# GpSimd makes three or four of each sixteen products with C in place, in room taken from the packed dt rows

## The edit

The array xds, which held the 16 dt rows of each batch in columns of its own (four slices of 512), holds them in four partition ranges of one slice; a second slice takes the B and C rows. The room left is a third dBu buffer and a fourth hC buffer. For states 1, 4, 9 of each group in the first layer and 1, 3, 5, 9 in the second, VectorE scans into the hC buffer in place of the PSUM bank, and GpSimd multiplies that buffer with C in place, two steps later. All groups go round four hC buffers. ScalarE copies the projected rows in two pieces, dt_proj is loaded four times, the zero fill of the expert rows comes from another tile, and one ScalarE copy waits for it.

```diff
-        xds = sb("xds", [P, B, L])
+        xds = sb("xds", [P, 2, L])
+        extra = sb("extra", [P, 2 * 512])
+
+        def of_batch(b, rows):
+
+            return slice(P // B * b, P // B * b + rows)
...
-        dBu = [wk(4), wk(5)]
+        dBu = [wk(4), wk(5), extra[:, 0:512]]
...
-                nc.gpsimd.memset(dtwT[:, :], 0.0).then_inc(pad0, 1)
-                nc.gpsimd.memset(xds[:, :, :], 0.0).then_inc(pad0, 1)
+                nc.gpsimd.memset(wk(16), 0.0).then_inc(pad0, 1)
...
-                    nc.scalar.copy(xds[0:48, b, :], XD[0:48, :]).then_inc(xds_done, 1)
+                    nc.scalar.copy(xds[of_batch(b, 2 * NS), 1, :], XD[0:2 * NS, :])
+                    nc.scalar.copy(xds[of_batch(b, NR), 0, :], XD[2 * NS:48, :]).then_inc(xds_done, 1)
...
-            hC = [wk(6), wk(7), wk(8), wk(19)]
-            side.y_done = y_done
-
-            def paired(g):
-
-                return g >= side.PAIRS
+            hC = [wk(6), wk(7), wk(8), extra[:, 512:1024]]
+            side.y_done, side.zeroed = y_done, zeroed
...
+            POOL_STATES = ((1, 4, 9), (1, 3, 5, 9))
+
+            def by_pool(s):
+                return s % NS in POOL_STATES[across(s // NS)]
+
+            def pool_products(n):
+                return sum(by_pool(s) for s in range(n))
+
+            def dve_products(n):
+                return n - pool_products(n)
...
+                return i % 4
+
+            def when(g, i):
+
+                return max(i + (3 if by_pool(g * NS + i) else 1), when(g, i - 1) if i else Y_AT + 2)
...
-                    src = xds[P // 2:P, 0, :].unsqueeze(1).broadcast_to([P // 2, 2 * moes[k].tiles, D])
-                    sp.dma_start(xs_d[k].rearrange("(t p) d -> p t d", p=P // 2), src).then_inc(zeroed, 16)
+                    src = wk(16).unsqueeze(1).broadcast_to([P, moes[k].tiles, D])
+                    sp.dma_start(xs_d[k].rearrange("(t p) d -> p t d", p=P), src).then_inc(zeroed, 16)
...
-                    nc.tensor.matmul(YS[:, :], dtwT[:, g % NJ * P:(g % NJ + 1) * P], xds[:, g // NJ % B, :],
+                        pe.wait_ge(dt1_in, 32 * B)
+                    rows = of_batch(g // NJ % B, NR)
+                    nc.tensor.matmul(YS[:, :], dtwT[rows, g % NJ * P:(g % NJ + 1) * P], xds[rows, 0, :],
...
+                    if by_pool(g * NS + i):
+                        pe.wait_ge(pC_done, pool_products(g * NS + i + 1))
                     else:
-                        pe.wait_ge(hC_done, g * NS + u[0] + 1)
+                        pe.wait_ge(hC_done, dve_products(g * NS + i + 1))
...
-                    at_least(act, hC_done, s - 3)
+                    if s >= 4 and by_pool(s - 4):
+                        act.wait_ge(scan_done, s - 3)
+                    elif s >= 4:
+                        act.wait_ge(hC_done, dve_products(s - 3))
...
-                    at_least(pool, scan_done, s - 1)
-                    nc.gpsimd.tensor_tensor(dBu[i % 2], du[g % 2], Bb[:, i, :], ALU.mult).then_inc(dBu_done, 1)
+                    at_least(pool, scan_done, s - 2)
+                    nc.gpsimd.tensor_tensor(dBu[s % 3], du[g % 2], Bb[:, i, :], ALU.mult).then_inc(dBu_done, 1)
...
+                    if i >= 2 and by_pool(s - 2):
+                        if g % NJ == 0 and (i - 2) // 4 not in {a // 4 for a in range(i - 2) if by_pool(g * NS + a)}:
+                            pool.wait_ge(C_in[(i - 2) // 4], (vb + 1) * 16)
+                        pool.wait_ge(scan_done, s - 1)
+                        h = hC[ring(s - 2)]
+                        nc.gpsimd.tensor_tensor(h, h, Cb[:, i - 2, :], ALU.mult).then_inc(pC_done, 1)
...
+                if by_pool(s):
+                    return
...
+                hC_free(dve, s)
+                nc.vector.tensor_tensor(hC[ring(s)], H[i % 4][:, :], Cb[:, i, :], ALU.mult).then_inc(hC_done, 1)
+
+            def hC_free(dve, s):
                 was = next((s - d for d in range(1, min(s, NS) + 1) if ring(s - d) == ring(s)), None)
                 if was is not None:
-                    v, u = unit(was)
-                    if len(u) == 2 and was % NS == u[1]:
-                        dve.wait_ge(pool_added, pairs0[was // NS] + pairs[was // NS].index(u) + 1)
-                    else:
-                        dve.wait_ge(sum_done, sums0[was // NS] + v + 1)
-                if s == side.PAIRS * NS + 3:
-                    side.past(dve, "vtr_done", B * NJ)
-                nc.vector.tensor_tensor(hC[ring(s)], H[i % 4][:, :], Cb[:, i, :], ALU.mult).then_inc(hC_done, 1)
+                    dve.wait_ge(sum_done, was + 1)
...
-                    nc.vector.tensor_tensor_scan(H[i % 4][:, :], H[i % 4][:, :], dBu[i % 2], 0.0,
+                    if by_pool(s):
+                        hC_free(dve, s)
+                    nc.vector.tensor_tensor_scan(hC[ring(s)] if by_pool(s) else H[i % 4][:, :], H[i % 4][:, :], dBu[s % 3], 0.0,
                                                  ALU.mult, ALU.add).then_inc(scan_done, 1)
...
+                        if t0 == 0 and r == 1:
+                            act.wait_ge(self.zeroed, 32)
...
+            "x_proj": give(f"x_proj{k}", np.roll(a[p + "x_proj_w"].T, -16, axis=1)),
```

More of the change, by code:

```diff
@@ L246, in sync @@
                         sp.dma_start(t_sb[k][:, :], mix[k][t_d]).then_inc(late_in[k], 16)
-                sp.wait_ge(pad0, 4)
-                sp.dma_start(dtwT[0:NR, :], mix[0]["dt_proj"]).then_inc(late_in[0], 16)
+                for b in range(B):
+                    sp.dma_start(dtwT[of_batch(b, NR), :], mix[0]["dt_proj"]).then_inc(late_in[0], 16)
                 sp.dma_start(X[:, :, :], x.rearrange("(t p) d -> p t d", p=P)).then_inc(x_in, 16)
@@ L256, in sync @@
                     sp.wait_ge(xds_done, n + 1)
-                    sp.dma_start(bc_d[b + k * B], xds[NR:NR + 2 * NS, b, :]).then_inc(x1_out if k else bc_out[b], 16)
+                    sp.dma_start(bc_d[b + k * B], xds[of_batch(b, 2 * NS), 1, :]).then_inc(x1_out if k else bc_out[b], 16)
                     if k == 1:
-                        sp.dma_start(dt1_d[b], xds[0:NR, b, :]).then_inc(x1_out, 16)
+                        sp.dma_start(dt1_d[b], xds[of_batch(b, NR), 0, :]).then_inc(x1_out, 16)
             def tensor(pe, mid):
@@ L307, in tanh @@
                     nc.scalar.activation(cth[j % 2], cv[j % 2], ACT.Tanh).then_inc(th_done, 1)
-                act.wait_ge(pad0, 4)
+                act.wait_ge(pad0, 3)
                 act.wait_ge(chain, 4)
@@ L328, in scalar @@
                         for i in range(2):
-                            act.wait_ge(late_in[i], (64, 48)[i])
+                            act.wait_ge(late_in[i], (48 + 16 * B, 48)[i])
                             nc.scalar.activation(An[i][:, :, :], An[i][:, :, :], ACT.Exp).then_inc(expa, 1)
@@ L376, in free @@
                     eng.wait_ge(xp_done, 2 * B * NJ)
+                if name == "sp zeros":
+                    eng.wait_ge(pad0, 3)
                 if name == "sp W":
@@ L385, in free @@
                     eng.wait_ge(xds_done, B + 1)
-                    eng.wait_ge(late_in[0], 64)
+                    eng.wait_ge(late_in[0], 48 + 16 * B)
                 if name == "act":
@@ L402, in scan_stage @@
             dA_done, dBu_done, scan_done, hC_done = sem("s_dA_done"), sem("s_dBu_done"), sem("s_scan_done"), sem("s_hC_done")
-            sum_done, y_done, picked, pool_added, sq_done = (sem("s_" + a) for a in ("sum_done", "y_done", "picked", "pair_added", "square_done"))
+            sum_done, y_done, picked, pC_done, sq_done = (sem("s_" + a) for a in ("sum_done", "y_done", "picked", "pC_done", "square_done"))
             dt1_in, u1_in, zeroed = sem("s_dt1_in"), [sem(f"s_u1_in{b}") for b in range(B)], sem("s_zeroed")
-            PAIRED = False
@@ L407, in scan_stage @@
             ud_done = sem("s_ud_done")
             H, YS = bank[0:4], bank[4]
-            hC = [wk(6), wk(7), wk(8), wk(19)]
-            side.y_done = y_done
-            def paired(g):
-                return g >= side.PAIRS
+            hC = [wk(6), wk(7), wk(8), extra[:, 512:1024]]
+            side.y_done, side.zeroed = y_done, zeroed
             def across(g):
                 return g >= GROUPS // 2
-            single = [(i,) for i in range(NS)]
-            mixed = [u for q in range(0, NS, 4) for u in ((q, q + 1), (q + 2,), (q + 3,))]
@@ L422, in scan_stage @@
[L422 to L426, removed]
+            Y_AT = 1
+            POOL_STATES = ((1, 4, 9), (1, 3, 5, 9))
+            def by_pool(s):
+                return s % NS in POOL_STATES[across(s // NS)]
@@ L475, in loads @@
                         sp.wait_ge(dBu_done, g * NS + i + 1)
-                        sp.wait_ge(hC_done, g * NS + i + 1)
+                        sp.wait_ge(hC_done, dve_products(g * NS + i + 1))
+                        at_least(sp, pC_done, pool_products(g * NS + i + 1))
                         if vb < B - 1:
@@ L480, in loads @@
                     if g == 0 and i < 2:
+                        if i == 0:
```

(70 more changed lines are left out.)

## The program it belongs to

```python
delta = softplus(einsum('er,brl->bel', dt_proj_w, dt_lo) + dt_proj_b)
A = -exp(A_log)
def step(state, xs):
    d_t, B_t, C_t, u_t = xs
    dA = exp(d_t[..., None] * A)
    state = state * dA + (d_t * u_t)[..., None] * B_t[:, None, :]
    y_t = einsum('ben,bn->be', state, C_t)
    return state, y_t
...
x = x + mixer0(ctx, layernorm(x)); x = x + moe0(layernorm(x))
x = x + mixer1(ctx, layernorm(x)); x = x + moe1(layernorm(x))
```

## Baseline

| | |
|---|---|
| median of three runs | 2219.22 us (2208.6 to 2219.73) |
| profiled execution | 2219.78 us, its span 2218.0 us |
| TensorE busy | 1891.8 us (85%) |
| VectorE busy | 1382.2 us (62%) |
| GpSimd busy | 993.6 us (45%) |
| ScalarE busy | 859.7 us (39%) |
| dBu products on GpSimd (L630) | 512 of 1278 ns |
| scans on VectorE (L686) | 512 of 1220 ns |
| products with C on VectorE (L663) | 512 of 671 ns |

### Profiler output for the unedited kernel

One profiled execution on the slowest core, in us unless ns is written; L12 is line 12 of the kernel. 1 busy time (PEld: TensorE's weight loads), 2 busy tenths in 40 slices (PEclk: granted clock), 3 DMA queues, 4 the chain that ended last, 5 costly groups with the idle time before them and its releaser, 6 DMA issues. The chain is left out here.

```text
span 2218.0 us, 20008 instructions
## 1 busy us (share of the span) xinstructions
PE 1891.8 (85%) x5807; PEld 941.3 (42%) x5807; DVE 1382.2 (62%) x1893; ACT 859.7 (39%) x1388; POOL 993.6 (45%) x879
## 2 busy tenths in 40 slices
PE   8846778779688676799999963999999999999997
PEld 2212233334233443455555532555455555555553
DVE  6799998899889886798889887564211111011100
ACT  5746554546465445456565641110011111111111
POOL 0057766676667647566666664110741110111111
PEclk9978799899899689899999965899999999999998
DMA  5099300301302104767868705212656665666554
GB/s 195 29 307 198 152 10 10 152 14 47 127 39 101 70 24 171 286 238 269 326 230 331 274 29 197 74 57 87 235 163 175 182 177 172 171 188 177 175 155 150
DMA packets 102630, 341.71 MB, mean 154 GB/s; under 512 B 16944, under 2 KB 17968, under 8 KB 84480
## 3 DMA queue, kind: packets, MB, share of 16 engines
q1 hardware_dynamic: 89008, 312.09, 41.1%
q0 software_dynamic: 13520, 28.40, 5.8%
HBM read 276.53 MB, written 65.74 MB: 154 GB/s over the span
## 5 line engine op out<-in xcount | busy, mean ns | idle before, releaser
L630 POOL TENSOR_TENSOR work<-work,big 128x512 f32<-128x512 f32 x512 | 652.6, 1278 | 336.4 <-DVE bank L686 335.1
L686 DVE TENSOR_TENSOR_SCAN bank<-bank,work 128x512 f32<-128x512 f32 x512 | 624.5, 1220 | 92.4 <-ACT bank L588 63.6
L588 ACT ACTIVATE bank<-work,An 128x512 f32<-128x512 f32 x512 | 347.4, 690 | 297.0 <-DVE work L663 295.4
L529 PE MATMUL bank<-work,ident 128*128 128x512 f32 x512 | 302.7, 696 | 136.4 <-DVE work L663 111.0
L663 DVE TENSOR_TENSOR work<-bank,big 128x512 f32<-128x512 f32 x512 | 343.7, 671 | 4.4 <-PE bank L529 3.4
L1783 PE MATMUL bank<-Y,big 128*128 128x512 f32 x528 | 257.9, 592 | 0.0
L510 PE MATMUL bank<-ident,work 128*128 128x128 f32 x1024 | 177.1, 308 | 87.9 <-DVE work L663 87.8
L1621 POOL DMA_INDIRECT out_rows<-Y,meta x39 | 61.3, 1572 | 376.1 <-ACT Y L1293 260.2
L1316 DVE SCALAR_TENSOR_TENSOR work<-work,bank 128x352 f32<-128x352 f32 (+1 forms) x62 | 35.9, 579 | 307.2 <-ACT work L1306 307.2
L529 PEld LDWEIGHTS bank<-work,ident 128*128 128x128 f32 x512 | 93.8, 212 | 309.4 <-DVE work L663 233.1
L510 PEld LDWEIGHTS bank<-ident,work 128*128 128x128 f32 x1024 | 135.1, 157 | 190.6 <-DVE work L663 146.2
(11 more groups left out here) (256 smaller groups left out, 2405.1 us busy)
## 6 DMA issues: line engine op xcount, KB each, us to landing
big<-bc_d SPq DMA_DIRECT2D x64, 1024.0 KB, 6.7
work<-gate SPq DMA_DIRECT2D x39, 704.0 KB, 4.3
work<-up SPq DMA_DIRECT2D x39, 704.0 KB, 4.1
W<-gate SPq DMA_DIRECT2D x23, 1024.0 KB, 4.9
W<-up SPq DMA_DIRECT2D x23, 1024.0 KB, 4.9
W<-down SPq DMA_DIRECT2D x23, 1024.0 KB, 5.3
work<-down SPq DMA_DIRECT2D x39, 512.0 KB, 3.8
work<-xs_d SPq DMA_DIRECT2D x62, 256.0 KB, 4.9
```

The lines of the kernel that those rows point to most:

```text
L529: nc.tensor.matmul(YS[:, :], ident[:, :], hC[ring(g * NS + u[0])], start=v == 0, stop=v == len(units[g]) - 1).then_inc(sum_done, 1)
L588: nc.scalar.activation(H[i % 4][:, :], delta[g % 2], ACT.Exp, scale=An[vb // B][:, g % NJ, i:i + 1]).then_inc(dA_done, 1)
L630: nc.gpsimd.tensor_tensor(dBu[i % 2], du[g % 2], Bb[:, i, :], ALU.mult).then_inc(dBu_done, 1)
L686: nc.vector.tensor_tensor_scan(H[i % 4][:, :], H[i % 4][:, :], dBu[i % 2], 0.0, ALU.mult, ALU.add).then_inc(scan_done, 1)
```

## Expected

VectorE was taken to set the pace in most stretches of the 512 scan steps, TensorE to limit the second layer. 2219 - 22 (first layer) - 14 (second) = 2183 us, range 2155 to 2210 us, to hold 8 times in 10.

## Measured

Run time stayed within half a per cent, down by 0.43%.

The change took the median from 2216.69 us to 2206.82 us (19 runs each): a ratio of 0.9957, 95% interval 0.9946 to 0.9967, so 9.9 us less. 36 us less had been forecast.

What follows compares the result with a forecast made beforehand.

Steps and rivals of the forecast that it cites:

- VectorE is freed of 66 us at most: Both layers' scans: each product handed to GpSimd frees 0.59 us of VectorE, 28 us and 38 us, 66 us at most.
- of 28 us in the first layer only 6 would be lost, to bursts of GpSimd, so 22 gained: First layer: 48 products free 28 us; bursts of two GpSimd operations in one step take 6 us off, leaving 22.
- the strongest way to a slower kernel: GpSimd, in order, delivers dBu late at each product: up to 77 us; half gives 2258 us; slower by over 0.5%: 0.08.
- 14 of 38 us let through, because TensorE is nearly full: Second layer: TensorE 92.76 and 95.54 of 100 us busy at 1000 to 1200 us; VectorE's relief mostly becomes waits, 14 gained.
- The packing was to cost about nothing: Projections: eight more small copies, under 1 us each, and the zero fill from another tile cost about nothing.
- the third dBu buffer only to cover one burst: Scan steps: two GpSimd operations take 2.55 us against VectorE's 1.72; third buffer covers one burst, states 1, 3, 5 partly.
- the sign: Whole kernel: faster by over 0.5% given 0.77, within 0.5% 0.15, slower by over 0.5% 0.08.

## Afterwards

### Why the prediction was right in direction and wrong in size

**VectorE is freed of 66 us at most.** Its busy time fell by 64.7 us, but that this meets 66 is luck. The handover alone, everything else equal, took 49.7 us off, because VectorE's copies by predicate and gate operations grew longer beside a busier GpSimd. The other 15 us are the third dBu buffer's (16.2 us, mostly shorter copies) less 1.2 us for the rest of the change.

**The step that failed: of 28 us in the first layer only 6 would be lost, to bursts of GpSimd, so 22 gained.** The groups of the first layer took 589.6 us before and 585.3 after, a gain of 4.3, and 2.9 of it was lost at the start. With the handover undone alone they took 578.6, so the handover cost 6.7 us there. The prediction looked only at whether dBu would come late. It did not ask what a scan into a product buffer now has to wait for. In a PSUM bank a scan needs its bank free; in a product buffer it needs TensorE to have added up the product of four states before. In both layers that sum stands behind the end of the group before, the dt matmul and ScalarE's two reads of the one bank that all of them share; in the second TensorE's expert matmuls come between as well.

**The main cause.** The handover itself brought nothing: with it undone alone the kernel took 2203.6 us, against 2206.8 with it, where 36 us had been forecast for it. It took 49.7 us of busy time off VectorE and put 66.3 us of waits for a free product buffer on it, where before there were none. (The waits given here and below are told apart by when each scan's own dA and dBu were ready. The profile names TensorE for 48.5 us of the 66.3; for the others both inputs had been ready for over 1 us, and they vanish with one more buffer like the rest.) With one more buffer for the one state in each group that waited most, and the handover as it was, the kernel took 2190.1 us: 16.8 us less, more than the whole change had brought. The other 50 us of the wait were not gained, mostly because the scans then waited for dA: 99.6 us in place of 57.5.

**A second cost, of like size: GpSimd's multiplications.** That dBu would come late was the strongest way to a slower kernel. It was real and small: scans waited for GpSimd 36.5 us, against 27.4 before and 26.2 with the handover undone alone. What the prediction gave no term is that GpSimd's work makes VectorE's own longer. With its 112 multiplications left out (the sums are then of other data) the kernel took 2184.4 us, 22.4 less, and 15.2 us of that is VectorE's busy time for the same instructions; the wait for a buffer stayed at 63.3 us. The two costs make 39.2 us together, as much as was missing from the handover (36 forecast and 3.3 lost), but no run removed both, so that they add up is not shown.

**The second layer: 14 of 38 us let through, because TensorE is nearly full.** The layer gained 9.6 us, 4.9 of which the buffers brought with no handover. TensorE had a part in it, though by another way than its full load alone: 42.4 us of the waits for a product buffer lay here. With one more buffer and without ScalarE's table loads, the handover gained nothing in this layer (596.8 us with it, 595.8 without). That TensorE's load is the reason there was not tested.

**The buffers and the packing: no term of their own.** The packing was to cost about nothing, and the third dBu buffer only to cover one burst. Both are wrong, and that is where the measured gain came from. With no handover, the third dBu buffer brought 21.7 us (2225.3 us with two, 2203.6 with three), 18.0 us of it in shorter copies by predicate. The rest without it cost 8.5 us, 3 of them at the start. The sum of the change is then 8.5 - 21.7 + 3.3 = -9.9 us, taken in this order; with the handover in, the buffer may be worth something else. So the sign was right by luck, for a reason that did not bring it.

**What took the rest.** Besides GpSimd's multiplications it is ScalarE, in the first layer. Leaving out its two table loads a group, with one more product buffer in, raised what the handover gives in the first layer from 5.2 to 18.2 us; for the whole kernel, where the second layer gave nothing more, only from 13.5 to 17.2 us.

### What to carry to other kernels

When an operation is taken off the busiest engine, write down what the operations that stay now wait for, not only whether the new engine keeps up. An output that moves from a buffer of its own into a shared ring takes over that ring's wait, one operation earlier and on the critical engine; here a single further buffer was worth 16.8 us, and the handover without it nothing. Count the waits by each operation's own inputs where a profile names only the signal that came last; here that moved 17.8 us from ScalarE and GpSimd to the buffer. And run the buffers alone: a helper in a bundle (here one more buffer for the producer) may bring all that the bundle gains.

### What the runs showed of the hardware

VectorE's copy by predicate, with all operands in SBUF, took 1306 ns before, 744 ns with three dBu buffers and no handover, and 1016 ns with the handover. The product, with one input in PSUM, took 669 to 672 ns in all of them and the scan, over all 512, 1218 to 1220. The kernel before shows how:

```profile
192.58 1.27 POOL L630 TENSOR_TENSOR work<-work,big 128x512 f32<-128x512 f32 x1
192.77 1.66 DVE L647 COPY_PREDICATED work<-work 128x512 f32<-128x512 uint32 x1
```

The copy starts under a GpSimd product and ends at 194.43 us, 0.58 us after the product's end at 193.85. So did 24 of the 32 copies, each ending 0.58 to 0.61 us after the product that was running; the other 8 began beside none and took 0.72 to 0.75 us. The copy waits for the end of GpSimd's operation and then runs. With no handover, 24 of the 32 met one with two dBu buffers, and 1 with three. GpSimd is hit as well; in the changed kernel:

```profile
228.77 1.07 DVE L651 COPY_PREDICATED work<-work 128x512 f32<-128x512 uint32 x1
...
229.19 1.75 POOL L631 TENSOR_TENSOR work<-work,big 128x512 f32<-128x512 f32 x1
```

Its dBu takes 1.75 us where others take 1.29. So these operations, with all data in SBUF, take longer when they meet, and a deeper buffer, which lets GpSimd run ahead, changes how often. The Trainium skill, "SBUF — State Buffer", section "SBUF: two separate sides", has VectorE and GpSimd share one pair of ports under an exclusive lock, held for the whole instruction, which VectorE needs among others for operations with two SBUF inputs while GpSimd's reads SBUF. The trace agrees: the copy ends 0.58 to 0.61 us after GpSimd's product, and the VectorE product with its one SBUF input stayed at 669 to 672 ns.

A change of ScalarE's function table took 1.28 us, in the kernel with the fifth buffer at 218.73 us for instance, and the dA behind it began at 220.02, at once. The Trainium skill, "ScalarE: Activation LUTs", section "What ACT_TABLE_LOAD costs", gives about 1283 ns for the load, which the trace agrees with, and some 1380 ns of draining beside it, which this row does not show. Leaving out two loads a group shortened the kernel without handover by 23.3 us (2203.56 to 2180.28), of 85 us of ScalarE's busy time (864.0 to 779.1).
